# Subtracting a row maximum from transposed attention scores: its two parts turned to rows on TensorE, then one product per tile

**Profiler page.** One profiled execution on the slowest core, in us unless ns is written; L12 is line 12 of the kernel. 1 busy time (PEld: TensorE's weight loads), 2 busy tenths in 40 slices (PEclk: granted clock), 3 DMA queues, 4 the chain that ended last, 5 costly groups with the idle time before them and its releaser, 6 DMA issues. The chain is left out here.

```text
span 1111.5 us, 22554 instructions; the slowest of 8 cores (1105.4 to 1111.5 us)
## 1 busy us (share of the span) xinstructions
PE 995.4 (90%) x7452; PEld 869.0 (78%) x7548; DVE 794.5 (71%) x1576; ACT 786.5 (71%) x2522; POOL 649.1 (58%) x801
## 2 busy tenths in 40 slices
PE   4499999999999999899998899999999999519998
PEld 3288889989898988788988889898989888515443
DVE  4444877787778678767786578777877777787754
ACT  3359787878887887587966788788778967314553
POOL 2242585968587768565957568767776867521000
PEclk9779999999999999899998999999999999759999
DMA  3132133204220432022200432132112320000000
GB/s 89 29 84 65 34 87 76 60 10 98 56 52 14 94 73 55 4 56 68 67 22 3 99 80 56 28 79 64 45 40 67 72 82 1 10 19 1 6 5 10
DMA packets 39490, 54.52 MB, mean 49 GB/s; under 512 B 11280, under 2 KB 29136, under 8 KB 39248
## 3 DMA queue, kind: packets, MB, share of 16 engines
q1 hardware_dynamic: 39216, 52.78, 19.9%
q10 hardware_dynamic: 160, 0.30, 0.1%
HBM read 5.85 MB, written 1.05 MB: 6 GB/s over the span
## 5 line engine op out<-in xcount | busy, mean ns | idle before, releaser
L1165 PE MATMUL bank<-kv_part,pick 128*128 128x256 f32 x1536 | 256.7, 303 | 6.4 <-DVE k_selected L1335 5.6
L1165 PEld LDWEIGHTS bank<-kv_part,pick 128*128 128x128 f32 x1536 | 209.6, 193 | 18.2 <-issue 7.7
L1144 PEld LDWEIGHTS bank<-v_block_mean,prob_t 128*128 128x128 f32 x1536 | 189.9, 193 | 8.3 <-issue 4.6
L1144 PE MATMUL bank<-v_block_mean,prob_t 128*128 128x34 f32 x1536 | 194.0, 272 | 2.6 <-ACT prob_t L929 2.3
L1431 DVE TENSOR_REDUCE o_tok<-v_prod 128x128 f32<-128x512 f32 (+2 forms) x124 | 116.9, 948 | 80.5 <-POOL v_prod L802 64.0
L603 POOL TENSOR_TENSOR v_prod<-v_sel,exps 128x512 f32<-128x512 f32 x124 | 130.6, 1054 | 42.0 <-DVE o_tok L1431 26.2
L1322 DVE TENSOR_REDUCE c_scores<-bank 128x2 f32<-128x512 f32 (+1 forms) x192 | 131.7, 686 | 23.0 <-PE bank L1095 18.1
L760 POOL TENSOR_TENSOR v_prod<-tok_queries,tok_keys 128x256 f32<-128x256 f32 (+1 forms) x64 | 100.0, 1574 | 82.3 <-DVE exps L1375 64.4
L1335 DVE TENSOR_TENSOR k_selected<-bank,tok_queries 128x256 f32<-128x256 f32 x256 | 104.2, 418 | 52.6 <-ACT v_sel L839 52.4
L839 ACT ACTIVATE v_sel<-bank 128x256 f32<-128x256 f32 x256 | 102.2, 399 | 49.7 <-PE bank L1165 48.0
L937 ACT ACTIVATE pick<-bank 128x512 fp32r<-128x512 f32 x192 | 118.6, 618 | 7.7 <-PE bank L1130 0.8
(11 more groups left out here) (283 smaller groups left out, 2241.3 us busy)
## 6 DMA issues: line engine op xcount, KB each, us to landing
q_stack<-q_parts SPq DMA_DIRECT2D x256, 128.0 KB, 2.3
k_stack<-k_part SPq DMA_DIRECT2D x256, 32.0 KB, 1.9
prev_keys<-tok_keys SPq DMA_DIRECT2D x32, 63.5 KB
prev_values<-tok_values_gates SPq DMA_DIRECT2D x32, 63.5 KB
w_in<-attn_w SPq DMA_DIRECT2D x4, 396.0 KB, 3.6
q_parts<-moe_w SPq DMA_DIRECT2D x1, 1024.0 KB, 5.1
conv_w_raw<-conv_w SPq DMA_DIRECT2D x2, 288.0 KB, 4.6
tokens_dram<-tokens SPq DMA_DIRECT2D x2, 256.0 KB, 2.1
```

The source lines that it names most:

```text
L1144: last = mm(PV[:, i * VW:(i + 1) * VW], prob_t[k % 2][:, tile_cols(f * len(tiles) + i)], vc[g][:, f, head, :], start=f == 0, stop=f == nk - 1)
L1165: last = mm(GA[n % 2][:, t * 2 * GD:(t + 1) * 2 * GD], pick[k % 2][:, tile_cols(f * len(tiles) + j - tiles[0])], cols, start=f == 0 and a ...
```

**Timings so far.**

| | before |
|---|---|
| median of 3 runs | 1115.49 us (1114.94 to 1116.01) |
| the profiled execution's own time | 1113.27 us |
| its span, slowest core | 1111.5 us (cores 1105.4 to 1111.5) |
| TensorE busy | 995.4 us, 90% of the span |
| TensorE weight loads | 869.0 us, 78% |
| VectorE busy | 794.5 us, 71% |
| ScalarE busy | 786.5 us, 71% |
| GpSimd busy | 649.1 us, 58% |
| mean granted TensorE clock of the cores | 0.949 to 0.958 |

**Task.**

```python
kc = kb.mean(3); vc = vb.mean(3)                      # means of blocks of 4 tokens
sc = einsum('bhsd,bhnd->bhsn', q, kc) * scale         # token against block
pc = msoftmax(sc, blk_end <= t)                       # masked, minus its maximum, exponentiated
oc = einsum('bhsn,bhnd->bhsd', pc, vc)
sel_scores = where(not_own, pc, -1.0)
top_idx = top_k(sel_scores, 1)                        # the best other block of each token
sk, sv = keys and values of the own and the best block
of = msoftmax(q . sk) . sv
```

**Modification.** The two parts of a unit's maximum now lie in one 128 by 128 tile: the high part in columns 0 to 3, the low part in columns 4 to 7, zeros elsewhere. In the next step, behind the first gather, TensorE multiplies this tile with the identity into the bank FI, which also takes the first-hit sums; ScalarE copies the result, the parts as rows, from PSUM to fp32r. The transposed scores then take one product per tile, with a column of constant signs (-1 for the high row, +1 for the low row) broadcast as weights and the rows as the moving operand. The first-hit sums wait for that copy, since they share the bank; the transposed scores wait for it too, now ahead of the subtraction only.

```diff
--- before.py
+++ after.py
@@ -270,7 +270,6 @@
                 load_image(act, 0)
                 act.wait_ge(made, 2)
                 nc.scalar.activation(st.ident_r[:], st.ident_f[:], ACT.Copy).then_inc(rounded, 1)
-                nc.scalar.activation(st.minus_ident_r[:], st.ident_f[:], ACT.Copy, scale=-1.0).then_inc(rounded, 1)
 
                 def image_signs(b):
 
@@ -300,7 +299,7 @@
                     act.wait_ge(t_done, b + 1)
                     nc.scalar.activation(tok[b][:].rearrange("p (m r) d -> p m r d", m=HALVES),
                                          ps_t[b][:, :].rearrange("p (r m d) -> p m r d", m=HALVES, d=D), ACT.Copy).then_inc(t_copied, 1)
-                act.wait_ge(rounded, 2)
+                act.wait_ge(rounded, 1)
 
 
             @block.tensor
@@ -422,6 +421,7 @@
         kv = [st.kv0, [sb(f"kv_part{i}_1", [P, TILES, 2, GD], F32R) for i in range(2)]]
         vc = [sb(f"v_block_mean{i}", [P, HALVES, GH, VW], F32) for i in range(GROUPS)]
 
+        MOST = len(UNIT_TILES[0])
         hot_t = [sb(f"hot_t{i}", [P, CHUNK], BF16) for i in range(2)]
         pick = [sb(f"pick{i}", [P, CHUNK], F32R) for i in range(2)]
         prob_t = [sb(f"prob_t{i}", [P, CHUNK], F32) for i in range(2)]
@@ -430,7 +430,9 @@
         v_sel = [sb(f"v_sel{i}", [P, TILES, GD, BLK], F32) for i in range(GROUPS)]
         o_cmp = [sb(f"o_cmp{i}", [P, TILES, GH, VW], F32) for i in range(GROUPS)]
         c_sc = [sb(f"c_scores{i}", [P, 2, TILES, GH], F32) for i in range(GROUPS)]
-        max_part = [[sb(f"max{i}_part{part}", [P, TILES, GH], F32R) for part in range(2)] for i in range(GROUPS)]
+        max_pair = [sb(f"max_parts{i}", [P, P], F32R) for i in range(2)]
+        max_rows = [sb(f"max_rows{i}", [P, P], F32R) for i in range(2)]
+        row_signs = sb("row_signs", [P, MOST], F32R)
         f_sc = [sb(f"f_scores{i}", [P, TILES, GH, 2 * BLK], F32) for i in range(GROUPS)]
         w_sc = [sb(f"w_scores{i}", [P, 2, TILES, GH], F32) for i in range(GROUPS)]
 
@@ -462,7 +464,7 @@
 
         AX = [st.bank[1], st.bank[5]]
         names = """w_split w_split2 ln_step var_ready rstd_ready h_ready
-            centred gained qk_split tok_copied k_low v_low scored max_ready high_max low_max
+            centred gained qk_split tok_copied k_low v_low scored max_ready high_max low_max rows_done rows_copied signs_ready
             hot_ready first_done pick_ready gathered sel_copied k_prod_ready k_sel_ready
             scored_t prob_ready cmp_done cmp_copied local_prod local_ready c_step ex_in ex_out gate_in_ready
             den_ready share_step v_weighed v_prod_ready o_ready y_added vc_step vc_ready prev_moved
@@ -906,14 +908,19 @@
 
                     head, tiles, _ = unit(k)
                     js = slice(tiles[0], tiles[-1] + 1)
-                    high, low = max_part[g]
+                    high, low = (max_pair[k % 2][:, lo:lo + len(tiles)] for lo in (0, MOST))
                     act.wait_ge(m["max_ready"], gi * UNITS + k + 1)
-                    copy(high[:, js, head], c_sc[g][:, 0, js, head]).then_inc(m["high_max"], 1)
+                    copy(high, c_sc[g][:, 0, js, head]).then_inc(m["high_max"], 1)
                     act.wait_ge(m["high_max"], gi * UNITS + k + 1)
-                    for j in tiles:
-                        last = nc.scalar.activation(low[:, j, head:head + 1], c_sc[g][:, 0, j, head:head + 1], ACT.Identity,
-                                                    bias=high[:, j, head:head + 1].bitcast(F32), scale=-1.0)
+                    for i, j in enumerate(tiles):
+                        last = nc.scalar.activation(low[:, i:i + 1], c_sc[g][:, 0, j, head:head + 1], ACT.Identity,
+                                                    bias=high[:, i:i + 1].bitcast(F32), scale=-1.0)
                     last.then_inc(m["low_max"], 1)
+
+                def keep_rows(gi, g, k):
+
+                    act.wait_ge(m["rows_done"], gi * UNITS + k + 1)
+                    copy(max_rows[k % 2][:], FI[:, 0:P]).then_inc(m["rows_copied"], 1)
 
                 def hot_keys(gi, g, k):
 
@@ -950,6 +957,8 @@
                     one, two, three = (behind(gi, k, lag) for lag in (1, 2, 3))
                     if three:
                         keep_selected(*three, 0)
+                    if one:
+                        keep_rows(*one)
                     if two:
                         keep_compressed(*two)
                         pick_first(*two)
@@ -1102,19 +1111,24 @@
                     w = len(tiles) * P
                     if follows:
                         pe.wait_ge(m["hot_ready"], u0 + k)
-                    pe.wait_ge(m["low_max"], u0 + k + 1)
                     for f in range(nk):
                         mm(ST[:, f * w:(f + 1) * w], ks[:, head, tile_cols(f)], qs[:, head, tiles[0] * P:(tiles[-1] + 1) * P],
                            start=f == 0, stop=False)
                     mm(ST[:, (nk - 1) * w:nk * w], st.ident_bf[:], st.mask_t[nk - 1][:].unsqueeze(1).to_broadcast([P, len(tiles), P]),
                        start=False, stop=False)
                     by_half = ST[:, 0:nk * w].rearrange("p (f n) -> p f n", f=nk)
-                    for part, ident in zip(max_part[g], (st.minus_ident_r, st.ident_r)):
-                        for i, j in enumerate(tiles):
-                            last = mm(by_half[:, :, i * P:(i + 1) * P], part[:, j, head:head + 1].to_broadcast([P, P]),
-                                      ident[:].unsqueeze(1).to_broadcast([P, nk, P]), start=False,
-                                      stop=part is max_part[g][1] and i == len(tiles) - 1)
+                    pe.wait_ge(m["rows_copied"], u0 + k + 1)
+                    for i in range(len(tiles)):
+                        last = mm(by_half[:, :, i * P:(i + 1) * P], row_signs[:, i:i + 1].to_broadcast([P, P]),
+                                  max_rows[k % 2][:].unsqueeze(1).to_broadcast([P, nk, P]), start=False, stop=i == len(tiles) - 1)
                     last.then_inc(m["scored_t"], 1)
+
+                def transpose_max(gi, g, k):
+
+                    pe.wait_ge(m["low_max"], gi * UNITS + k + 1)
+                    if gi * UNITS + k >= 2:
+                        pe.wait_ge(m["pick_ready"], gi * UNITS + k - 1)
+                    mm(FI[:, 0:P], max_pair[k % 2][:], st.ident_r[:], start=True, stop=True).then_inc(m["rows_done"], 1)
 
                 def first_hit(gi, g, k, follows):
 
@@ -1122,6 +1136,7 @@
                     head, tiles, nk = unit(k)
                     w = len(tiles) * P
                     pe.wait_ge(m["hot_ready"], u0 + k + 1)
+                    pe.wait_ge(m["rows_copied"], min(u0 + k + 2, GIS * UNITS))
                     if follows:
                         pe.wait_ge(m["pick_ready"], u0 + k)
                     src = hot_t[k % 2]
@@ -1174,6 +1189,8 @@
                         scores(gi, gi % GROUPS, k)
                     if three:
                         gather(*three, 0)
+                    if one:
+                        transpose_max(*one)
                     if two:
                         compressed(*two)
                         first_hit(*two, follows(two))
@@ -1186,6 +1203,7 @@
 
                 for p in PLAN[START]:
                     piece(p)
+                pe.wait_ge(m["signs_ready"], 3)
                 for gi in range(GIS):
                     for k in range(UNITS):
                         step(gi, k)
@@ -1478,6 +1496,9 @@
 
                 for n in ("aux_free0", "aux_free1"):
                     dve.sem_inc(m[n], 1)
+                tt(row_signs[:], st.ident_f[:, MOST:2 * MOST], st.ident_f[:, 0:MOST], ALU.subtract).then_inc(m["signs_ready"], 1)
+                for t in max_pair:
+                    v.memset(t[:].bitcast(F32), 0.0).then_inc(m["signs_ready"], 1)
                 dve.sem_inc(m["k_sel_ready"], 2)
                 dve.sem_inc(m["k_prod_ready"], 2)
                 dve.wait_ge(m["cols_loaded"], 16)
@@ -2072,7 +2093,6 @@
 def build_constants(nc, sb, st):
 
     st.ident_f = sb("identity_f32", [P, P], F32)
-    st.minus_ident_r = sb("minus_identity", [P, P], F32R)
     st.ident_r = sb("identity_f32r", [P, P], F32R)
     st.ident_bf = sb("identity_bf16", [P, P], BF16)
     st.minus_half = sb("minus_half", [P, TILES], F32)
```

**Outcome.** The kernel now needs 4.6% more time.

| | before | after |
|---|---|---|
| median | 1115.22 us (1112.42 to 1116.01, 4 runs) | 1166.72 us (1164.32 to 1167.60, 4 runs) |
| ratio | | 1.0464, 95% interval 1.0448 to 1.0480 |
| span of the slowest core | 1111.5 us | 1164.9 us |
| mean granted clock of the cores | 0.949 to 0.958 | 0.930 to 0.949 |

What follows compares the result with a forecast made beforehand. The prediction took TensorE to set the attention's pace: 41 us less there alone would give about 1074 us. With some 11 us lost to waits for ScalarE's copy it forecast 1085 us, range 1069 to 1109 us.

Steps and rivals of the forecast that it cites:

- the saving: On TensorE in the attention: 66 us of products go, 25 us of transposes come back, 41 us less.
- what the copy and the wait take back: In steps with token projections TensorE waits for ScalarE's copy; about a quarter of the gain is lost, some 11 us.
- The price of a product: TensorE's subtraction: 0.129 us per product or transpose; 512 removed products give 66 us, 192 transposes cost 25 us.
- TensorE sets the pace of a step, and a product taken out shortens it until another engine catches up: Attention: TensorE, busy 194.8 of 200 us with few waits, sets the end; 41 us less gives about 1074 us.
- ScalarE's load: 192 copies of 0.285 us add at most 55 us to ScalarE, part of it where ScalarE idles anyway.
- The wait: First-hit sums and subtraction wait for a same-step ScalarE copy behind any projection copies; some 11 us lost.
- The other side: ScalarE late in most steps: TensorE waits 0.3 us in 192 steps, 58 against 41 us saved, 1132 us; slower: chance 0.10.

**Why the prediction was wrong.**

The forecast was 1085 us; 1166.7 us were measured. The main cause is one dependency: in a step (one unit of the software pipeline, 192 in all) TensorE can't go on until ScalarE has copied the maximum's parts out of PSUM as rows in the same step, and ScalarE makes that copy late, in its order behind the projection copies and the copy of the gathered values. With the copy and the wait put into the kernel before, all else as it was, the time was 1174.2 us, against 1120.2 us with the copy alone: the wait costs 54 us. With the changed kernel's products, transposes and copies kept and the dependency cut, the time was 1119.6 us, 47 us less than the 1166.7 us of the change.

These four form a square:

| | nobody waits for the copy | TensorE waits for the copy |
|---|---|---|
| two products per tile | 1120.2 us | 1174.2 us |
| one product per tile, and transposes | 1119.6 us | 1166.7 us |

Down a column stands what the saved products are worth (0.6 and 7.5 us), across a row what the wait costs (54.0 and 47.1 us). The lower left kernel subtracts fixed rows instead of the maximum, so its data differ from the others'. The loss adds up: 5.6 us for the copy, 54.0 for the wait, 7.5 saved, 52.1 us in all, where 51.5 were lost. The prediction had two terms of it wrong: the saving, 41 us there, and what the copy and the wait take back, 11 us there.

- **The price of a product.** The prediction took 66 us for the removed products and 25 us for the transposes, 41 us net, from the spacing of eight products in a row. By the starts of the weight loads in the changed kernel it was 60.7 and 31.0 us, 29.7 us net. Right in kind, a quarter off, as time on TensorE; as time of the kernel it was worth far less.
- **TensorE sets the pace of a step, and a product taken out shortens it until another engine catches up.** This step failed. With half of the products taken out and nothing added, 60.7 us of work by the trace after the change (39.8 us by the same account of that kernel itself, where waits and a lower clock count in), the kernel took 1111.0 us against 1114.3 us, ratio 0.9969 (0.9958 to 0.9980): 3.3 us. The prediction read it from a busy time of 194.8 in 200 us for TensorE's products. But a product of 0.27 us starts 0.11 us after the last, so the records overlap, and a short wait between two starts leaves no idle time in the row. The weight loads in the same stretch were busy for 179.9 us, 90%, and eight loads of 0.19 us take 0.97 to 1.03 us together, so they overlap as well and even that overstates it. The Trainium skill ("Perfetto Trace Analysis", section "Identifying the Most-Contended Engine") holds that the busy share of matmuls is no good measure of how close a kernel is to the roofline, because matmuls are pipelined, and names the busy share of weight loads among the measures to use instead. This trace agrees with the first half; by the second, 90% against 83% for ScalarE, TensorE would still have been the engine to relieve, and 3.3 us says otherwise.
- **What holds the steps instead.** Look at one attention group of sixteen, one of the two in which nothing of the saving shows. VectorE has no idle stretch over 0.15 us in the steps of units 2 to 5, GpSimd none in units 6 to 8 and ScalarE none in units 8 to 11, while TensorE's weight loads idle for up to 0.93 us in a step. With half of the products gone, no step of that group changed by over 0.03 us, and the weight loads idled for up to 1.39 us. In another group the saving did show in two steps (0.44 and 0.24 us), then TensorE waited 1.63 us instead of 0.88 us for VectorE's maximum, its granted clock fell from 1.00 to 0.50, and that step took 2.23 us longer. So the work of VectorE, GpSimd and ScalarE, and who waits for whom among them, seems to set many of the steps. The clock is the smaller part: of the 128 groups on the eight cores, 63 had the clock at 1.00 with and without the products, and even these were only 0.36 us shorter on average, with some 3.8 us of work taken out of each. This is read from the traces; a kernel with less work on VectorE, GpSimd or ScalarE was not tried.
- **ScalarE's load.** The prediction put up to 55 us of copies on ScalarE and held that part of it would fall into idle time. The copies alone cost 5.6 us over the 1114.6 us measured beside them, ratio 1.0051 (1.0034 to 1.0068). It was right that the load is bearable, and about idle time as room as long as nobody waits for the copy: of the 31 us ahead of the compressed output's copy 16 were left with the copies alone. After the change 28 were left.
- **The wait.** This step failed in its size. The prediction saw that the first-hit sums (the TensorE products that share their PSUM bank with the parts) would wait for a copy of the same step, in steps where ScalarE has projections to copy, and put 11 us on it. The kind of step was right: the weight loads of these sums idled in 114 of the 143 steps in which ScalarE had such copies or other pieces ahead of the rows, and in none of the 48 without. The wait came to 98.8 us more on TensorE between the compressed products and the first-hit sums, 0.51 us per step on average; part of it only took the place of other waits, and the kernel lost 47.1 to 54.0 us by it, 0.25 to 0.28 us per step. The prediction had taken ScalarE's idle time ahead of the compressed output's copy (31 us in 170 steps) as room for the copy; but that idle time lies in the steps in which ScalarE is early, and the wait arises in those in which it is late: of the 192 steps after the change, 76 have such idle time, 114 have the wait, and none has both (stretches over 0.15 us). The wait also seems to feed itself: ScalarE, held up for 58.1 us ahead of the pick (7.7 us before) by the late first-hit sums, comes later to what follows.
- **The other side.** The prediction named the mechanism that won and gave a slower kernel a chance of 0.10: 0.3 us of waiting per step, 58 us, with the full saving of 41 us set against it, 1132 us. The wait was near what it cost (47.1 to 54.0 us); the saving was not, worth at most 7.5 us.

Moving the dependency did not remove it. With the rows in the bank of the transposed scores, instead of that of the first-hit sums, the kernel took 1140.1 us: the first-hit sums ran at once, and the transposes and the transposed scores waited for ScalarE instead. With the transpose ahead of the gather and the copy ahead of the projection copies it took 1128.3 us: the first-hit sums ran at once again, but the transpose waited for ScalarE's split of the maximum. The Trainium skill ("PSUM — Partial Sum Buffer", section "PSUM bank collisions raise a hardware error") asks for semaphores by bank and quadrant, or simply by bank, and not by address. The kernel's attention has all eight banks in use, so rows that go through PSUM had to share one and bring a wait with it. No run here shows a collision.

The granted clock is a smaller part. The changed kernel's cores had a mean of 0.930 to 0.949, against 0.949 to 0.958 before. But the kernel before with the copy and the wait took 1174.2 us at 0.947 to 0.954, so the wait costs its 54 us nearly without it. And of the 128 groups on the eight cores, the 55 with the clock at 1.00 before and after the change are 3.1 us longer on average; over sixteen groups that would be 50 us, an estimate, of the 51.5 us lost.

**What to carry to other kernels.**

An engine's busy share shows that it works, not that the step waits for it: before counting a saving, look at who waits for whom around a step, and if waits run in a ring, price a removed instruction by leaving it out in a trial. A result that goes from one engine to another and back within a step cost here what the other engine was late in its order, and not the copy's length; a step of lag for the answer (not tried here), or work left where it needs none, would avoid that. Idle time of an engine counts as room only if it lies in the steps, and at the place in the order, where the new work comes.

**What was not expected of the hardware.**

With work taken from TensorE its granted clock was lower: with half of the subtraction's products, and a constant in place of each maximum, the cores' means were 0.934 to 0.943, against 0.949 to 0.958 before, and the stretch from 130 to 330 us had 0.97 instead of 1.00. At one place TensorE waited 1.63 us instead of 0.88 us, and then ran for some 7 us at 0.50, that is 1.2 instead of 2.4 GHz, where the kernel before stayed at 1.00; eight products took 1.75 instead of 1.05 us. So part of what a removed product saves can be taken back behind the wait that it lengthens. It is a small part here: an attention group (there are sixteen) was 0.36 us shorter where the clock stayed at 1.00, which over all would be some 6 us, an estimate, where 3.3 us were measured. The Trainium skill ("TensorE: Matmul & The Clock Gate", section "The HAM clock gate") tells of the same two levels, with the lower as the default that activity releases. The trace agrees in the two levels, and in that the clock came back to 1.00 behind that stretch of products.
